# Flamingo block: latents and attention as one block, with the rows of three batches prepared inside the attention steps

**Profiler page.** How to read it: one execution, slowest core, us unless ns; L and a number is a source line. 1 busy time by engine, 2 the same in 40 slices (tenths; PEclk the granted TensorE clock), 3 DMA queues, 4 the chain that set the end, 5 groups by cost and what they waited for, 6 DMA issues and landing times. The chain is left out here.

```text
span 1383.0 us, 23486 instructions
## 1 busy us (share of the span) xinstructions
PE 1207.1 (87%) x6698; PEld 1035.8 (75%) x6699; DVE 948.7 (69%) x1653; ACT 755.7 (55%) x1440; POOL 444.1 (32%) x393
## 2 busy tenths in 40 slices
PE   6988499999951599989998999999975799999996
PEld 4566388888841478867886788778765699999995
DVE  5668576666629478837883788588856567776773
ACT  2115366666623267736773677367721566666663
POOL 0001222222310045514551456155600244444442
PEclk9995599999985699999998999999975899999998
DMA  8402677676612622422242224223138432222221
GB/s 304 188 1 88 260 250 243 221 243 230 209 58 95 198 62 67 117 64 62 65 120 64 62 62 123 62 61 85 39 110 333 164 87 34 34 38 38 35 35 26
DMA packets 52306, 160.19 MB, mean 116 GB/s; under 512 B 6816, under 2 KB 24992, under 8 KB 43648
## 3 DMA queue, kind: packets, MB, share of 16 engines
q1 hardware_dynamic: 42000, 142.65, 32.7%
q0 software_dynamic: 9792, 16.52, 5.8%
q10 hardware_dynamic: 432, 0.01, 0.0%
HBM read 102.66 MB, written 21.89 MB: 90 GB/s over the span
## 5 line engine op out<-in xcount | busy, mean ns | idle before, releaser
L1448 POOL TENSOR_TENSOR p_Pr<-p_Pr,p_rden 128x1024 f32<-128x1024 f32 x128 | 242.3, 1894 | 344.2 <-DVE p_rden L1384 344.2
L768 PE MATMUL ps<-e_Ws,e_xT 128*128 128x342 f32 (+1 forms) x1488 | 309.3, 357 | 2.5 <-DVE e_xT L900 2.5
L768 PEld LDWEIGHTS ps<-e_Ws,e_xT 128*128 128x128 f32 x1488 | 250.5, 192 | 23.2 <-issue 3.2
L1335 ACT CAST p_Ph<-ps 128x512 fp32r<-128x512 f32 x256 | 138.7, 591 | 89.9 <-PE ps L1264 89.8
L1392 DVE TENSOR_TENSOR p_Pl<-ps,p_Ph 128x512 fp32r<-128x512 f32 x256 | 164.0, 682 | 14.3 <-ACT p_Ph L1335 14.0
L1379 DVE TENSOR_REDUCE p_nmax<-ps 128x1 f32<-128x1024 f32 x128 | 154.8, 1209 | 13.0 <-PE ps L1255 12.8
L906 DVE TENSOR_TENSOR e_act<-e_act,ps 128x342 f32<-128x342 f32 (+1 forms) x124 | 71.5, 576 | 116.7 <-PE ps L768 111.4
L1327 ACT ACTIVATE p_Pr<-ps,p_nmax 128x1024 f32<-128x1024 f32 x128 | 144.5, 1129 | 11.7 <-DVE p_nmax L1379 11.7
L1255 PE MATMUL ps<-p_K,p_Q 128*128 128x512 f32 x512 | 144.6, 404 | 1.7 <-DMA p_Q<-p_qHL 1.7
L1264 PEld LDWEIGHTS ps<-const,p_Pr 128*128 128x128 f32 x1024 | 116.3, 140 | 39.1 <-DVE p_Pl L1392 18.3
L1264 PE MATMUL ps<-const,p_Pr 128*128 128x128 f32 x1024 | 136.5, 275 | 10.3 <-POOL p_Pr L1448 7.8
(11 more groups left out here) (186 smaller groups left out, 1838.9 us busy)
## 6 DMA issues: line engine op xcount, KB each, us to landing
e_W<-in_We SPq DMA_DIRECT2D x46, 1024.0 KB, 5.6
W_all<-in_We SPq DMA_DIRECT2D x8, 2136.0 KB, 14.5
p_K<-p_kHL SPq DMA_DIRECT2D x64, 256.0 KB, 4.4
p_Q<-p_qHL SPq DMA_DIRECT2D x64, 256.0 KB, 4.5
W_down<-in_We SPq DMA_DIRECT2D x1, 8192.0 KB, 24.0
kv_in<-kv_t SPq DMA_DIRECT2D x3, 2048.0 KB, 10.2
normed<-t_XN SPq DMA_DIRECT2D x8, 512.0 KB, 6.5
X<-in_x SPq DMA_DIRECT2D x1, 2048.0 KB, 12.3
```

The costliest lines, as they stand in the source:

```text
L768: mm = pe.matmul(out, lhs(i, k), rhs(j, k), start=start and m == 0, stop=stop and m == len(parts) - 1)
L1335: act.copy(Ph[(t // 2) % 2][:, 4 * g:4 * g + 4, (t % 2) * P:(t % 2 + 1) * P], ps[:, BTA + g, :].rearrange("p (c q) -> p c q", q=P)).then_i ...
L1448: pool.tensor_tensor(Pr[t % 3][:], Pr[t % 3][:], rden[:, t:t + 1].broadcast_to([P, KEYS]), ALU.mult).then_inc(s_norm, 1)
```

**Starting point.**

| what | us |
|---|---|
| time, median of 3 runs (1373.49 to 1379.2) | 1376.99 |
| the profiled execution, its own time | 1384.9 |
| its span | 1383.0 |

**Reference program.**

```python
x = x + jnp.tanh(g_xattn[0]) * _L0_xattn_ref(_layernorm(x), ctx_1024, ctx_1024, ...)
x = x + jnp.tanh(g_ffn[0]) * _L0_ffn_ref(_layernorm(x), ...)
x = x + jnp.tanh(g_xattn[1]) * _L1_xattn_ref(ctx_1024, _layernorm(x), ...)
x = x + jnp.tanh(g_ffn[1]) * _L1_ffn_ref(_layernorm(x), ...)

def _L1_xattn_ref(x, latents, ...):          # H, Dh = 8, 64
    xn = layer_norm(x, ln_media_w, ln_media_b)
    zn = layer_norm(latents, ln_lat_w, ln_lat_b)
    q = (zn @ Wq).reshape(b, Nz, H, Dh).transpose(0, 2, 1, 3)
    kv_in = jnp.concatenate([xn, zn], axis=1)       # 512 + 512 keys
    k, v = (kv_in @ Wk), (kv_in @ Wv)               # then split into heads
    alphas = jax.nn.softmax(jnp.einsum('bhqd,bhfd->bhqf', q * scale, k), axis=-1)
    out = jnp.einsum('bhqf,bhfd->bhqd', alphas, v)
    return out.transpose(0, 2, 1, 3).reshape(b, Nz, H * Dh) @ Wout
```

**Change tried.**

`latents` and `perceiver` become one block, `attention`. The media statistics are taken in the retention block, the media rows are no longer prepared in `route(0)`, and the attention's weights are loaded and split at the end of the first experts. The two layer norm passes become one, with a variance formula that holds both. Batch 0 is prepared first; for batches 1 to 3 media and latents are normalised on POOL, turned on PE in four rounds of 256 rows, scaled and rounded on ACT and their low part taken on POOL, at the steps 6, 14, 22 and 25 of the batch before. The batch loop is written out. The functions `latents`, `kv_turn`, `kv_affine`, `kv_affine_1`, `kv_low`, `kv_store` and `add_outputs` are gone.

```diff
...
+        if twice:
+            link(e.tensor_scalar(var, total, 1.0 + EPS, EPS * EPS, ALU.mult, ALU.add))
+        else:
+            link(e.tensor_scalar(var, total, EPS, None, ALU.add))
         e.sem_inc(self.ln_var, 1)
...
                         e.wait_ge(x_new, TB * (b + 1))
                         self.ln_tiles(e, X, range(TB * b, TB * (b + 1)))
+                        if b == 0:
+                            e.wait_ge(self.s_ahead, 32)
+                        if b < B - 1:
+                            self.ln_tiles(e, self.C, range((16 * b + 2) // 3, (16 * b + 18) // 3), self.cstats)
...
                     pe.matmul(ps[:, BC, 0:T * E], self.const_of("ones"), flat(ohs),
                               start=True, stop=True).then_inc(s_rank, 1)
-                    if layer == 0:
-                        self.kv_turn(pe, C)
...
                     if layer == 0:
-                        self.ln_stats(e, C, link)
-                        for t in range(T):
-                            self.normalise(e, C[:, t, :], C[:, t, :], t).then_inc(self.kv_norm, 1)
+                        self.ln_chain(e, link, self.cstats, self.cmean, self.crstd)
                     e.wait_ge(s_log, T)
                     logits = ps[:, BL, 0:T * E].rearrange("p (t e) -> p t e", e=E)
...
                     every(sp, fetch)
+                    sp.dma_start(self.W_raw[:], ins["Wvkq1"]).then_inc(self.s_wraw, 16)
+                    self.load_media(sp, 0)
...
+                    def split_high():
+                        act.wait_ge(self.s_wraw, 16)
+                        for w in range(3):
+                            act.copy(self.W_att[:, 0, w], self.W_raw[:, w]).then_inc(self.w_high, 1)
...
+                        if not resident and isinstance(n, int) and n == units - 1:
+                            split_high()
...
+                    def split_low():
+                        for w in range(3):
+                            pool.wait_ge(self.w_high, w + 1)
+                            pool.tensor_tensor(self.W_att[:, 1, w], self.W_raw[:, w], self.W_att[:, 0, w].bitcast(F32),
+                                               ALU.subtract)
...
+                        split_low()
                     scatter(slots - 1, (slots - 1) % 2)
...
+    def load_media(self, sp, b):
+        sp.dma_start(self.ctx_n[:], self.ins["ctx"].rearrange("(t p) d -> p t d", p=P)[:, b * TB:(b + 1) * TB, :]
+                     ).then_inc(self.s_ctx, 16)
...
-                body(B - 1, True)
+            made_in = lambda b, t: t in project_at and not (b == B - 1 and project_at[t] >= PROJ)
             score_at = {4: 0, 6: 1}
+            round_at = {6: 0, 14: 1, 22: 2, 25: 3}
+            round_in = lambda b, t: 4 * (b + 1) + round_at[t] if t in round_at and b < B - 1 else None
+            Z = lambda t: Ph[t // 8][:, t % 8, :].bitcast(F32)
+            lat_n = lambda b, j: Pr[0][:, j * D:(j + 1) * D] if b == 0 else N4[:, j, :]
+            round_bank = lambda g: g if g < 4 else BP
+            def round_val(g):
+                if g >= 4:
+                    return val[:]
+                whole = Pr[1 + g // 2][:].rearrange("p (k s) -> p k s", k=KC)
+                return whole[:, :, g % 2 * R:(g % 2 + 1) * R]
+            def round_out(g, part):
+                b, r = divmod(g, 4)
+                at = r % 2 * R
+                if b and r < 2:
+                    return hold[:, part, :, at:at + R]
+                return kv[:, part, :, r // 2 * S + at:r // 2 * S + at + R]
...
+                    sp.wait_ge(kv_turned, 2)
+                    self.load_media(sp, 1)
+                    stack(0, 0)
...
-                            stack(b, HP)
-                    stack(0, 0)
-                    batches(sp, body)
+                        if b < B - 1:
+                            sp.wait_ge(kv_low, 4 * (b + 1) + 2)
+                            for part in range(2):
+                                sp.dma_start(kv[:, part, :, 0:S].bitcast(F32), hold[:, part].bitcast(F32)).then_inc(s_kv, 16)
+                            if b + 2 < B:
+                                sp.wait_ge(kv_turned, 4 * (b + 1) + 4)
+                                self.load_media(sp, b + 2)
+                            stack(b + 1, 0)
...
+                    def turn_kv(g):
+                        b, r = divmod(g, 4)
+                        pe.wait_ge(s_media if r < 2 else s_lat, 4 * b + 2 * (r % 2) + 2)
+                        if g >= 4:
+                            pe.wait_ge(proj_l, made["proj"] + 1)
+                            pe.wait_ge(kv_aff, 2 * g)
+                        for k in range(KC):
+                            for i in range(2):
+                                j = 2 * (r % 2) + i
+                                src = N4[:, j, :] if r < 2 else lat_n(b, j)
+                                mm = pe.transpose(ps[:, round_bank(g), k * R + i * P:k * R + (i + 1) * P],
+                                                  src[:, k * P:(k + 1) * P], self.ident)
+                        mm.then_inc(kv_turned, 1)
+                        made["round"] = g + 1
...
                     def project(b, m):
+                        b, m = b + m // PROJ, m % PROJ
                         p, part = m // 3, m % 3
                         w, a = (WQ, S) if part == 2 else (WK, part * S)
-                        if m == PROJ:
-                            pe.wait_ge(s_kv, b * 16 + 80)
-                        p %= HP
+                        if m == 0 and b:
+                            pe.wait_ge(s_kv, 32 * b)
+                        elif m < 2:
+                            pe.wait_ge(kv_low, 4 * b + 2 * m + 2)
...
+                            pe.wait_ge(kv_aff, 2 * made["round"])
                         exact(ps[:, BP, :], lambda i, k: W[:, i, w, k, p * P:(p + 1) * P],
                               lambda j, k: kv[:, j, k, a:a + S]).then_inc(proj, 1)
+                        made["proj"] = b * PROJ + m + 1
...
+                    turn_kv(0)
+                    turn_kv(1)
+                    project(0, 0)
+                    values(0, 0)
+                    turn_kv(2)
+                    turn_kv(3)
+                    values(0, 1)
+                    values(0, 2)
+                    project(0, 1)
+                    project(0, 2)
+                    for b in range(B):
+                        for c in range(3 if b == 0 else 0, KT):
+                            values(b, c)
...
+                            if made_in(b, t):
                                 project(b, project_at[t])
+                            if round_in(b, t):
+                                turn_kv(round_in(b, t))
                             if t == 2:
...
+                    def affine(g):
+                        b, r = divmod(g, 4)
+                        latent = r // 2
+                        act.wait_ge(kv_turned, g + 1)
+                        if g > 4:
+                            act.wait_ge(kv_low, g)
+                        for k in range(KC):
+                            act.activation(round_val(g)[:, k, :], ps[:, round_bank(g), k * R:(k + 1) * R], ACT.Identity,
+                                           bias=self.lnw[:, 2 * latent + 1, k:k + 1],
+                                           scale=self.lnw[:, 2 * latent, k:k + 1]).then_inc(kv_aff, 1)
+                        act.wait_ge(kv_aff, 2 * g + 2)
+                        if b >= 2 and r < 2:
+                            act.wait_ge(s_kv, 32 * (b - 1))
+                        act.copy(round_out(g, 0), round_val(g)).then_inc(kv_high, 1)
...
+                    affine(0)
+                    affine(1)
+                    self.ln_sqrt(act, slice(0, TB))
+                    split_high(0, 0)
+                    values_high(0, 0)
+                    affine(2)
+                    affine(3)
+                    values_high(0, 1)
+                    values_high(0, 2)
+                    split_high(0, 1)
+                    split_high(0, 2)
+                    for b in range(B):
+                        for c in range(3 if b == 0 else 0, KT):
+                            values_high(b, c)
...
+                            if b == 0 and t == 4:
+                                self.ln_sqrt(act, slice(TB, T))
...
+                            if round_in(b, t):
+                                affine(round_in(b, t))
...
+                    e.wait_ge(self.s_ctx, 16)
+                    for j in range(TB):
+                        self.normalise(e, N4[:, j, :], N4[:, j, :], j, self.cmean, self.crstd).then_inc(s_media, 1)
+                    e.wait_ge(s_z[0], 16)
+                    for t in range(TB):
+                        e.tensor_tensor(X[:, t, :], X[:, t, :], Z(t), ALU.add).then_inc(s_new, 1)
+                    e.wait_ge(s_new, TB)
+                    self.ln_tiles(e, X, range(TB))
+                    self.ln_chain(e, link, self.stats, self.mean, self.rstd, slice(0, TB), twice=True)
```

(145 more changed lines are left out.)

219 lines of the change are left out of this document (63 added, 156 removed).

**Outcome.** The kernel now needs 2.8% less time.

The changed kernel takes 1340.22 us (median of 4 runs, 1332.91 to 1341.43) where the one before takes 1378.1 us (4 runs, 1373.49 to 1380.92): 37.9 us less, ratio 0.9717 with a 95% interval of 0.9673 to 0.9762. The profiled execution of before (1384.9 us) lay some 7 us above its median, so the two spans, 1383.0 and 1339.4 us, differ by 43.6 us.

The account below looks back on a forecast made before the run. TensorE was taken to bound the attention's steps, one VectorE chain the entry before them. Terms -39 + 2 - 8 + 1 + 12 + 4 - 5 = -33 us gave 1344 us, range 1325 to 1362.

Parts of the forecast that it names:

- The entry becomes 35 us: Attention's entry, first load to first score: cut from 73.8 us to 35 us by preparing only batch 0; gain 39 us.
- Routing loses 8 us: Routing: four VectorE operations no longer delayed by GpSimd's media subtractions, 8 us gained; removing the media norm itself gives nothing.
- The weights' split costs 2 us: Experts' tail: the weight split moved there delays ScalarE and the last scatter, +2 us.
- The moved statistics cost retention 1 us: Retention: the statistics moved into it cost 1 us.
- Transposes and stalls of the rounds give back 12 us: Attention steps: 16 transposes for each of three batches, together 6 us, plus ScalarE stalls in twelve rounds, about 6 us.
- The late statistics cost 4 us once: Attention steps: late statistics of batches 1 to 3, with a square root between exponentials, cost 4 us once.
- The written-out loop gives 5 us: Attention's batch loop: writing it out removes most of the 6.7 us of loop-edge waits, 5 us.
- The way to the other side: Steps: twelve rounds each stall 4 us instead of 0.5, written-out program waits for instructions; about 1386 us; slower: 0.02.

**Why the prediction was right, and where its terms were off.**

The main cause of the 37.9 us is the entry of the attention. Before, the outputs of all 16 tiles were added, normed twice, turned and split, and the weights split, in one chain, most of it VectorE's, in front of the first score: 73.8 us with TensorE busy for 24.09 of 74 us. After, only batch 0 stands there, and it takes 35.9 us. With the second layer norm pass alone taken out of the kernel before, the way fell to 61.0 us and the time by 11.6 us. With the latents of batches 1 to 3 taken out of that kernel too, the way fell to 52.6 us and the time by another 9.6 us. The last 16.7 us were not tried by themselves. By the timelines they are the stores of the other batches' rows to DRAM and the edge between two blocks (10.2 us), the weights' split (3.5 us) and the projection of the media's keys, which the change makes beside the latents' norm instead of behind it (5.4 us), less some 2 us by which the latents are ready later.

- **The entry becomes 35 us, -39.** It became 35.9 us, -37.9. The prediction had left room for VectorE and GpSimd meeting on the additions, and that was needed: VectorE's four additions took 1.03 us each where they had taken 0.52 us, and the seven operations of the statistics' chain 4.4 us against 1.3 us before.
- **Routing loses 8 us because GpSimd's subtractions no longer hold VectorE.** The stretch lost 8.9 us. With those subtractions alone made small in the kernel before, the time fell by 8.0 us and an operation of 2.68 us took 0.54 us. The Trainium skill (SBUF — State Buffer, "Who interferes with whom") says that a VectorE instruction with two SBUF inputs contends with a GpSimd instruction that reads SBUF, and that the later one waits until the first is done. The traces agree for operations with two SBUF inputs: one that started 0.06 us after a subtraction of 2.34 us took 2.68 us. The low part of the probabilities, one of whose inputs lies in PSUM, took 682 ns on average before and after, although GpSimd's busy time rose from 444.1 to 492.2 us. But two inputs are not the whole of it: a cast with one SBUF input took 2.27 us beside such a subtraction and 0.18 us without, and at the entry of the changed kernel the operation that takes the mean, also with one, took 0.65 us beside GpSimd's additions and 0.17 us before.
- **The weights' split costs 2 us at the experts' tail.** The stretch grew by 2.8 us.
- **The moved statistics cost retention 1 us.** It took 100.8 us, inside the 98.7 to 102.0 us that kernels with the old retention showed; no cost was seen.
- **Transposes and stalls of the rounds give back 12 us.** This term was mis-sized. With the rounds (the preparation of the next batch's rows inside the steps) left out of the changed kernel the time fell by 5.4 us and the steps by 6.5 us, against 7.2 us of transposes on TensorE. The 6 us of stalls from ScalarE's extra work did not show: ScalarE was busy for 271.07 of 412.5 us in the batches behind the first, and GpSimd for 210.67 us.
- **The late statistics cost 4 us once.** Without the statistics of batches 1 to 3 inside the first batch's steps the changed kernel took 1334.51 us, 5.7 us less, and that batch 6.1 us less. The longest wait behind them was 3.5 us; what followed ran in part at the lower clock, at 0.76 over 14 us where the kernel without them had 1.00.
- **The written-out loop gives 5 us.** The kernel before with its loop written out alone took 7.4 us less: the 6.7 us of waits at two edges, of which the prediction had counted most, and little more. In the trace of the kernel before a looped batch was 7 us longer than a written-out one, with a granted clock of 0.61 over 8 us behind an edge, but in another trace of the same loop only some 4 us. The Trainium skill (Runtime: NRT & Kernel Launch, "Instruction fetch mechanics") says that a taken branch out of the fetched pages breaks the sequential prefetch and stalls the engine. The waits at the edges were put down to issue and went away with the loop, which agrees, though no run here saw the fetches themselves.
- **Not in the sum:** the first score now comes out of a quiet TensorE. It waited 7.2 us for the query stack, where value products had filled most of that wait before, and the next 8.3 us ran at a granted clock of 0.78 against 1.00 before. With neither rounds nor late statistics counted, 3.7 us of the first batch's extra 11.7 us remain (11.7 - 1.9 - 6.1). That they are this slow start is argued from the clock, not tried; with the old entry the first batch took 118.7 to 122.8 us from one trace to the next, so part of them may be such variation.

The sum of the terms was -33 us and the measured difference -37.9 us. The gains were sized within 3 us each. What was given back was put at 19 us for tail, retention, rounds and statistics together and came to about 14 (2.8 + 5.4 + 5.7), and the loop gave 2 us more than thought. The terms so measured add up to about -40 us, and the slow start, not in them, goes the other way.

The way to the other side, that each round stalls the chain of score, softmax and transpose by 4 us, would have cost 48 us over twelve rounds; all rounds together cost 5.4 us.

**What to carry to other kernels.**

Where one engine's chain prepares all batches ahead of a stage that another engine bounds, prepare the first batch and put the rest inside the stage: of 37.9 us taken from the entry, the rounds brought back 5.4 us and the late statistics 5.7 us. Price such moved work by the bound engine's own instructions, and look separately for places where the bound engine is made to stop, since a stop costs its length and a slower clock behind it. Price a hardware loop's edge by the medians of the kernel with the loop written out: here two edges cost 7.4 us, close to their visible waits of 6.7 us, while one trace taken alone had suggested twice that.

**What the runs showed of the hardware that was not expected.**

- After a single wait of 3.5 us, TensorE got through 53 matrix products of mixed shapes in a window of 14 us at a granted clock of 0.76, where the kernel without the wait got through 92 at 1.00.
- Behind a wait of 3.4 us at the edge of a hardware loop the granted clock was 0.61 over 8 us, and the looped batch took 140.1 us; in another trace of the same loop, with a wait of 2.6 us, it took 136.8 us, and written out 133.1 us.
- VectorE operations on four columns, 0.17 to 0.19 us on sixteen columns before, took about 0.65 us each while GpSimd ran its additions back to back; those with one SBUF input were no faster than those with two.
